# A graph layer and a mixture-of-experts layer on one core: ten tiles written out in place of loops, a new order in layer 1, and the expert sum spread over four engines

**Trace summary.** One profiled execution on the slowest core, in us unless ns is written; L12 is line 12 of the kernel. 1 busy time (PEld: TensorE's weight loads), 2 busy tenths in 40 slices (PEclk: granted clock), 3 DMA queues, 4 the chain that ended last, 5 costly groups with the idle time before them and its releaser, 6 DMA issues.

```text
span 1272.9 us, 14679 instructions
## 1 busy us (share of the span) xinstructions
PE 809.4 (64%) x3099; PEld 462.8 (36%) x3099; DVE 711.4 (56%) x1428; ACT 276.9 (22%) x527; POOL 609.1 (48%) x616
## 2 busy tenths in 40 slices
PE   0274359888877776215757465665776575867777
PEld 0142114333333232104444343443554354545433
DVE  4768556777767674237443435353546354543767
ACT  0462402222222210000212111111121121113222
POOL 6322444556565565566553536354466546630012
PEclk9777669899998897657778787787877787878979
DMA  5623655666766667665764656555576646754774
GB/s 153 216 93 117 199 162 178 204 190 195 214 178 185 194 187 245 211 175 156 216 198 140 198 157 190 165 181 157 180 215 201 179 163 191 229 148 178 273 288 205
DMA packets 116549, 238.84 MB, mean 188 GB/s; under 512 B 53600, under 2 KB 57972, under 8 KB 112651
## 3 DMA queue, kind: packets, MB, share of 16 engines
q0 software_dynamic: 46176, 149.95, 38.8%
q1 hardware_dynamic: 54536, 40.85, 10.5%
q10 hardware_dynamic: 15810, 47.74, 10.2%
HBM read 201.28 MB, written 42.63 MB: 192 GB/s over the span
## 4 chain that ended last, share of the span: by engine, by line
PE 39%; issue 26%; DVE 16%; another core or an unknown queue 7%; ACT 3%; DMA 2%; DVEq 2%; ACTq 2%; POOL 1%; SPq 1%; POOLq 0%
PE pp L1147 13%; PE pp L1158 9%; PE pp L1180 4%; PE prow L1112 4%; PE prow L1098 3%; DVE weights L915 3%; DVE mem L1488 2%; DVE acc L904 2%; PE prow L1084 1%; PE pl L1136 1%; DVE mem L579 1%; PE pl L1126 1%; DVE mem L624 1%; DVE mem L571 1%
## 5 line engine op out<-in xcount | busy, mean ns | idle before, releaser
L848 POOL DMA_INDIRECT mem<-tab,ic x524 | 535.0, 1021 | 437.9 <-issue 198.0
L969 DVE TENSOR_TENSOR acc<-acc,mem 128x512 f32<-128x512 f32 x338 | 219.3, 697 | 186.0 <-issue 90.1
L1147 PE MATMUL pp<-xnT,weights 128*128 128x128 f32 x1280 | 200.2, 313 | 115.5 <-issue 115.2
L1147 PEld LDWEIGHTS pp<-xnT,weights 128*128 128x128 f32 x1280 | 187.2, 226 | 135.6 <-issue 135.4
L1158 PE MATMUL pp<-weights,mem 128*128 128x512 f32 x320 | 150.8, 618 | 6.2 <-ACT mem L1324 5.3
L904 DVE TENSOR_TENSOR acc<-acc,pp 128x1024 f32<-128x1024 f32 x90 | 109.6, 1218 | 72.0 <-PE pp L1180 44.7
L1305 ACT ACTIVATE mem<-pp,b1T 128x128 f32<-128x128 f32 x160 | 45.7, 368 | 374.0 <-remote 260.0
L1180 PE MATMUL pp<-weights,LT 128*128 128x512 bf16 x300 | 83.1, 428 | 55.2 <-DVE acc L904 22.1
L1112 PE MATMUL prow<-weights,aggT 128*128 128x512 f32 x152 | 80.2, 677 | 47.0 <-ACT aggT L1282 43.3
L915 DVE TENSOR_TENSOR weights<-weights,mem 128x1024 f32<-128x1024 f32 x83 | 101.8, 1226 | 9.3 <-DVE weights L915 5.8
L1180 PE MATMUL pp<-weights,slots 128*128 128x512 bf16 x300 | 78.9, 409 | 26.5 <-DVE acc L904 18.7
(11 more groups left out here) (312 smaller groups left out, 825.9 us busy)
## 6 DMA issues: line engine op xcount, KB each, us to landing
yd<-mem ACTq DMA_DIRECT2D x20, 1024.0 KB
weights<-yd SPq DMA_DIRECT2D x10, 2048.0 KB, 9.8
mem<-tab,ic POOLq DMA_INDIRECT x524
weights<-in_L_ffn_W SPq DMA_DIRECT2D x9, 512.0 KB
weights<-in_L_ffn_W ACTq DMA_DIRECT2D x7, 512.0 KB
LT<-ttd ACTq DMA_DIRECT2D x5, 640.0 KB
slots<-ttd ACTq DMA_DIRECT2D x5, 640.0 KB
ic<-idxf SPq DMA_DIRECT2D x175, 1.0 KB
```

Source lines behind the costliest of these rows:

```text
L848: g.indirect_dma_start(rings[l][:, j, :], None, table, bass.IndirectOffsetOnAxis(ic[:, j:j + 1], 0)).then_inc(s_gather[j], 16)
L969: v.tensor_tensor(acc[:, side, :], acc[:, side, :], rings[l][:, bass.ds(r % SLOTS, 1), :].rearrange("p a d -> p (a d)"), ALU.max).then_inc ...
L1147: ins = t.matmul(ph[w % 2][:, b * P:b * P + P], w1s[:, e, c, f * P:f * P + P], xnT[:, c, :], start=c == 0, stop=c == C - 1)
```

**Timings so far.**

| | before |
|---|---|
| time of the profiled execution | 1274.76 us |
| span of the profiled execution | 1272.9 us |
| instructions | 14679 |
| TensorE busy (matmul) | 809.4 us, 64% |
| VectorE busy | 711.4 us, 56% |
| ScalarE busy | 276.9 us, 22% |
| GpSimd busy | 609.1 us, 48% |
| chain that ended last | PE 39%, issue 26%, DVE 16%, another core or an unknown queue 7% |
| memory traffic over the span | 192 GB/s |

**Task.**

```python
def _graph_conv_max(x, src, dst, W_rel, b, W_root):
    agg = jax.ops.segment_max(x[src], dst, num_segments=N)      # N, D = 1250, 512
    agg = jnp.where(jnp.isfinite(agg), agg, 0.0)
    return agg @ W_rel.T + b + x @ W_root.T
...
    h = jax.nn.relu(_graph_conv_max(x, src, dst, W1_rel, b1, W1_root))
    h = jax.nn.relu(_graph_conv_max(h, src, dst, W2_rel, b2, W2_root))
...
    # experts: E, F, CAP = 8, 256, 512
    probs = jax.nn.softmax(x_flat @ Wr, axis=0)
    vals, idx = jax.lax.top_k(probs.T, C)
    selected = x_flat[idx]
    h = jax.nn.gelu(jnp.einsum('ecd,edf->ecf', selected, W1) + b1[:, None, :], approximate=False)
    out_e = jnp.einsum('ecf,efd->ecd', h, W2) + b2[:, None, :]
    output = jnp.zeros_like(x_flat).at[idx.reshape(-1)].add((vals[..., None] * out_e).reshape(-1, Dd))
...
    x = x + gnn(_layernorm(x))
    x = x + ffn(_layernorm(x)[None])[0]
```

**Change tried.**

- TensorE's, VectorE's and ScalarE's loops over the tiles are replaced by ten tiles written out, in layer 1, layer 2 and the sum. The loops over gathered rows inside a tile stay.
- Layer 1 on TensorE: the tile's own root transpose and product move to its last two pairs, and the previous tile's neighbour transpose moves forward to the gap between the second and the third pair.
- Layer 1 on VectorE: the single loop over gathered pairs becomes two, in other places between the ten selected pairs; the two numbers of a tile (`lo`, `m`) are read as one.
- The expert sum: TensorE had four experts and VectorE four. Now TensorE has three, VectorE three, and two are scaled by ScalarE and added by GpSimd.

```diff
@@ constants
-NPE = 4
+NPE, NDV = 3, 3
+NAC = NX - NPE - NDV
...
@@ numbers of the gathered pairs
+        after(v, cv, n_meta1)
+        cv.do(v.scalar_tensor_tensor(both1[:, :], meta1[:, 0:NQ], 64.0, meta1[:, NQ + 1:], ALU.mult, ALU.add))
...
@@ VectorE, layer 1
                 if isinstance(q, int):
-                    lo = v.value_load(meta1[0:1, q:q + 1], min_val=0, max_val=(NQ - 1) * LCAP // 2)
-                    m = v.value_load(meta1[0:1, NQ + 1 + q:NQ + 2 + q], min_val=MINP // 2 - 2, max_val=LCAP // 2 - 2)
+                    both = v.value_load(both1[0:1, q:q + 1], min_val=MINP // 2 - 2, max_val=NQ * LCAP // 2 * 64)
                     col = cap[:, q:q + 1]
                 else:
-                    lo = v.value_load(meta1[0:1, bass.ds(q, 1)], min_val=0, max_val=(NQ - 1) * LCAP // 2)
-                    m = v.value_load(meta1[0:1, bass.ds(NQ + 1 + q, 1)], min_val=MINP // 2 - 2, max_val=LCAP // 2 - 2)
+                    both = v.value_load(both1[0:1, bass.ds(q, 1)], min_val=MINP // 2 - 2, max_val=NQ * LCAP // 2 * 64)
                     col = cap[:, bass.ds(q, 1)]
+                lo, m = both // 64, both % 64
                 if not first:
                     v.wait_ge(S["fin"], q)
                     v.sem_inc(S["apart_v"], 1)
                 pool_pair(lo + 1)
                 pe_pair(q, 2)
                 pe_pair(q, 3)
-                pool_pair(lo + 2)
+                with v.Fori(2, m // 2 + 1) as i:
+                    pool_pair(lo + i)
                 pe_pair(q, 4)
-                with v.Fori(3, m) as i:
+                pe_pair(q, 5)
+                with v.Fori(m // 2 + 1, m) as i:
                     pool_pair(lo + i)
-                pe_pair(q, 5)
-                pool_pair(lo + m)
                 pe_pair(q, 6)
                 pe_pair(q, 7)
+                pool_pair(lo + m)
+                pe_pair(q, 8)
                 pool_pair(lo + m + 1)
-                pe_pair(q, 8)
                 pe_pair(q, 9)
...
@@ VectorE, layer 2 and the loops over tiles
             def vec_tile(q):
-                first = isinstance(q, int)
+                first = q == 0
                 k = l * NQ
-                if first:
+                if isinstance(q, int):
                     lo = v.value_load(meta[0:1, q:q + 1], min_val=0, max_val=(NQ - 1) * MAXR)
                     m = v.value_load(meta[0:1, NQ + 1 + q:NQ + 2 + q], min_val=MINR - 1, max_val=RUN)
                 else:
                     lo = v.value_load(meta[0:1, bass.ds(q, 1)], min_val=0, max_val=(NQ - 1) * MAXR)
                     m = v.value_load(meta[0:1, bass.ds(NQ + 1 + q, 1)], min_val=MINR - 1, max_val=RUN)
-                col = cap[:, q:q + 1] if first else cap[:, bass.ds(q, 1)]
+                col = cap[:, q:q + 1]
...
             if l == 0:
                 vec_tile_1(0, 0)
-                with v.Fori(0, NQ // 2 - 1) as i:
-                    for u in range(2):
-                        vec_tile_1(i * 2 + (1 + u), 1 - u)
-                vec_tile_1(NQ - 1, 1)
+                for q in range(1, NQ):
+                    vec_tile_1(q, q % 2)
             else:
                 v.wait_ge(S["fin"], NQ)
                 vec_tile(0)
-                with v.Fori(1, NQ) as q:
+                for q in range(1, NQ):
                     vec_tile(q)
 
 
...
@@ TensorE
-            def neighbours_product(q):
+            def neighbours_product(q, cs=range(C)):
 
                 k = l * NQ
-                t.wait_ge(S["aTe"], k + (q + 1))
-                if l:
-                    t.wait_ge(S["h2"], q)
-                for c in range(C):
+                if cs[0] == 0:
+                    t.wait_ge(S["aTe"], k + (q + 1))
+                    if l:
+                        t.wait_ge(S["h2"], q)
+                for c in cs:
                     ins = t.matmul(pg, aggT[:, c, :], wrel[l][:, c, :], start=l == 1 and c == 0, stop=c == C - 1)
-                ins.then_inc(S["gn"], 1)
+                if cs[-1] == C - 1:
+                    ins.then_inc(S["gn"], 1)
 
...
+                def own(q, u):
+                    pairs(q, u, (8,))
+                    root(q)
+                    root_product(q, (0, 1))
+                    pairs(q, u, (9,))
+                    root_product(q, (2, 3))
+
                 def pe_tile(q, u):
                     pairs(q, u, (0, 1))
-                    root(q - 1)
+                    neighbours(q - 1)
                     pairs(q, u, (2,))
-                    root_product(q - 1, (0, 1))
+                    neighbours_product(q - 1, (0, 1))
                     pairs(q, u, (3,))
-                    root_product(q - 1, (2, 3))
-                    neighbours(q - 1)
-                    pairs(q, u, (4, 5, 6))
-                    neighbours_product(q - 1)
+                    neighbours_product(q - 1, (2, 3))
+                    pairs(q, u, (4, 5))
+                    next_root(q - 1)
+                    pairs(q, u, (6,))
+                    next_root_product(q - 1, (0, 1))
                     pairs(q, u, (7,))
-                    next_root(q - 1)
-                    pairs(q, u, (8,))
-                    next_root_product(q - 1, (0, 1))
-                    pairs(q, u, (9,))
                     next_root_product(q - 1, (2, 3))
-
-                pairs(0, 0, range(PAIRS))
-                with t.Fori(0, NQ // 2 - 1) as i:
-                    for u in range(2):
-                        pe_tile(i * 2 + (1 + u), 1 - u)
-                pe_tile(NQ - 1, 1)
-                root(NQ - 1)
-                root_product(NQ - 1, range(C))
+                    own(q, u)
+
+                pairs(0, 0, range(8))
+                own(0, 0)
+                for q in range(1, NQ):
+                    pe_tile(q, q % 2)
...
-                with t.Fori(0, NQ - 2) as q:
+                for q in range(NQ - 2):
...
@@ ScalarE
+            def own_rows(q):
+
                 a.activation(xin[:, :], big_xs[:, bass.ds(q, 1), 1, :].rearrange("p a d -> p (a d)"), ACT.Copy)\
                     .then_inc(S["rin"], 1)
                 a.wait_ge(S["rT"], q + 1)
                 a.activation(rootT[:, :, :].rearrange("p c m -> p (c m)"), pt0, ACT.Copy).then_inc(S["rTe"], 1)
+
+            def act_tile_1(q, u=None, expert=False, last=False):
                 a.wait_ge(S["aT"], q + 1)
                 a.activation(aggT[:, :, :].rearrange("p c m -> p (c m)"), pt1, ACT.Copy).then_inc(S["aTe"], 1)
                 if u is not None:
                     .then_inc(S["h"], 1)
                 a.wait_ge(S["hT"], q + 1)
                 a.activation(xnT[:, :, :].rearrange("p c m -> p (c m)"), pt1, ACT.Copy).then_inc(S["hTe"], 1)
+                background(q)
+                if expert:
+                    expert_weights(q)
                 a.wait_ge(S["rp"], q + 1)
                 a.wait_ge(S["hs"], 16 * q + 16)
                 a.activation(x2t[:, :], pl[:, :], ACT.Copy).then_inc(S["r2"], 1)
                 a.wait_ge(S["r2"], q + 1)
                 a.dma_start(rootd[bass.ds(q, 1), :, :].rearrange("a p d -> (a p) d"), x2t[:, :]).then_inc(S["hs"], 16)
+                if not last:
+                    own_rows(q + 1)
 
...
-                    if w == NW - 2 and not isinstance(q, int):
+                    if w == NW - 2 and q < NQ - 2:
                         evacuate_agg(q + 1)
...
-                with a.Fori(0, 3) as i:
-                    for u in range(2):
-                        next_selectors(i * 2 + u, u)
-                        background(i * 2 + u)
-                        act_tile_1(i * 2 + u, u)
-                        expert_weights(i * 2 + u)
-                next_selectors(6, 0)
-                background(6)
-                act_tile_1(6, 0)
-                expert_weights(6)
-                next_selectors(7, 1)
-                background(7)
-                act_tile_1(7, 1)
-                with a.Fori(NX, NQ) as q:
-                    background(q)
-                    act_tile_1(q)
+                own_rows(0)
+                for q in range(NQ):
+                    if q + 2 < NQ:
+                        next_selectors(q, q % 2)
+                    act_tile_1(q, q % 2 if q + 2 < NQ else None, expert=q < NX - 1, last=q == NQ - 1)
             else:
                 load_ahead(0)
                 evacuate_agg(0)
-                with a.Fori(0, NQ - 2) as q:
+                for q in range(NQ - 2):
                     act_tile_2(q)
...
@@ the sum over the experts
-        with a.Fori(0, UQ) as i:
+        for i in range(UQ):
             for u in range(2):
                 q = i * 2 + u
                 a.wait_ge(s_free[u], i + 1)
...
                 for e in range(NPE):
                     a.activation(dg[:, u, e, :], ident[:, :], ACT.Copy,
                                  scale=wtok[:, bass.ds(q, 1), e].rearrange("p a -> p a")).then_inc(s_dg[u], 1)
+                a.wait_ge(S["y"], q + 1)
+                a.wait_ge(s_ya[u], i * NAC + NAC)
+                for k in range(NAC):
```

(34 more changed lines are left out.)

**Forecast.** The prediction took TensorE to set layer 2's pace with unexplained idle time, and gathers as the next limit. Savings of 105 (layer 2), 8 (expert sum) and 10 (layer 1) make 123 us: 1165 us, between 1095 and 1245.

**After the run.** The edit cost 3.5% of the run time.

The changed kernel took 1317.83 us (median of 10 runs, 1309.45 to 1343.23) against 1284.26 us for the kernel before in the runs beside it: a ratio of 1.0348, with a 95% interval of 1.029 to 1.0406. Some executions are a few per cent slower whatever the kernel, so the ratio, here and in the experiments, is taken over the fast ones of both kernels alone and is not the quotient of the two medians (1.026). By it the changed kernel is slower by 3.5%. The profiled execution took 1318.97 us, with a span of 1317.2 us against 1272.9, which is 44.3 us more.

A forecast was written before the change was run, and what follows sets the result against it.

The forecast's parts named there:

- a saving of 10 us: Layer 1: TensorE's work stays and the new order moves waits; the prediction gave it 10 us saved.
- The largest term, 105 us saved in layer 2: Layer 2, tiles written out: 50 to 53 us a tile against some 67, seven tiles times 15 us, about 105 us.
- the gaps at the experts' first product and at the router: Layer 2, TensorE waiting for its own instructions: 115.2 and 20.3 us, together 135.5, taken as the price of jumping back.
- ScalarE's gaps before the GELUs: Layer 2: ScalarE stands 11.23 us before a GELU, about 75 us over seven loop tiles, also put down to jumping back.
- The limit by gathers: Layer 2: 33.8 gathers a tile at 0.96 us and 0.30 to the next make 43 us a tile, the next limit.
- one product less on VectorE saves 0.9 us a tile: Expert sum, period 4.32 us a tile: taking one of four products from VectorE saves about 0.9 us a tile, 8 in all.
- The other side: Whole kernel: longer program's instructions brought in beside gathers, gaps in every tile and layer 1, 1330 us; chance of slower 0.07.

**Why the prediction was wrong.**

**The main cause of the outcome is in layer 1: +40.8 of the 44.3 us.** There a tile's own rows make a round trip between two engines: ScalarE copies them, TensorE transposes them, ScalarE copies the result back, and TensorE multiplies it. VectorE's two loops stretch the unbroken rows of gathers that GpSimd issues, one every 1.26 us. TensorE's and ScalarE's new order puts the round trip into the tail of such a row, ahead of the tile's last pair. TensorE then waits 64.4 us for the transposed rows, where it waited 5.3. With either half put back the wait is gone: 0.7 us with the old order on TensorE and ScalarE (kernel 1284.24 us), 6.9 us with the old order on VectorE (1286.0 us). With both halves kept and a memset between pairs of gathers in layer 1 it is 6.9 us too, and the kernel takes 1279.97 us with slower gathers (1314.25 on the same chip with unspaced gathers and only ScalarE's transfers moved). So the rows of gathers hold up the round trip, and not its place alone. The prediction gave layer 1 a saving of 10 us, since TensorE's work stayed and the new order only moved waits. It did take 21.2 us of waits away at the transposes and the selected pairs, between the first and the last maximum, but it added 59.1 us at the product of the own rows. The prediction did not ask which handshakes the new order makes the last pair wait for, and what GpSimd does at that time.

**The largest term, 105 us saved in layer 2, rested on a wrong source for the gaps.** The step said: the gaps at the experts' first product and at the router are the price of jumping back in a long loop, and so are ScalarE's gaps before the GELUs. With the loops written out and nothing else changed, the gaps at the first product were 142.4 us, where they had been 115.2. With a memset between pairs of gathers in layer 2 of the changed kernel they went from 141.8 us to nothing, and so did 263.2 us of waits before the GELUs that the profile puts down to no engine of the core ("remote"); its "issue" waits there rose by 32.5 us. So they come from the gathers, issued without room between them. The Trainium skill, "Runtime: NRT & Kernel Launch", section "Instruction fetch mechanics", says that a taken branch to a place outside the fetched pages costs a stall. Such stalls are not the source here: 142.4 us of gaps stand in code without a branch between tiles. Layer 2 took 7.6 us more in the changed kernel, and not 105 less.

**The limit by gathers was never reached at its own rate.** The prediction had gathers allow 43 us a tile and counted on 50 to 53. A gather still takes 0.96 us and 0.30 to the next, but no run has gathers at this rate without the gaps. With the memset between pairs the gathers of a tile need some 60 us (16.9 pairs of 3.55 us), and there they are the limit: TensorE's gaps gone, layer 2 only 15.5 us shorter, and VectorE waiting 281.9 us for gathers over the whole run. Whether 50 us a tile can be had is open.

**The expert sum saved 3.3 us and not 8, and sharing it shows no part in that.** From the weights of the rows to the end it took 55.1 us before, 51.8 in the changed kernel and 51.2 with the tiles written out but the sum unshared, in one profile each. The step "one product less on VectorE saves 0.9 us a tile" failed because the three products that are left take 3.62 us beside GpSimd's additions and 2.32 us without them. The Trainium skill, "SBUF — State Buffer", section "Who interferes with whom", says that a VectorE instruction with two inputs in SBUF contends with a GpSimd instruction that reads SBUF. The trace agrees: 3.62 against 2.32 us.

**The other side was named with nearly the right time and the wrong reason; that its time came near is luck.** The prediction had 1330 us if the longer program starved the engines of instructions. More instructions were fetched (24 packets on the instruction queue in place of 9). But the kernel before with its tiles written out took 1278.89 us, a ratio of 1.0117 with an interval of 0.9931 to 1.0302, and its layer 1 took 310.3 us against 314.9. Its layer 2 took 598.2 us against 578.3, and 582.4 to 593.8 in the five other kernels with layer 2 written out and unspaced gathers there, so a cost of writing out in layer 2 is not excluded. It is not what made the changed kernel slow: of its 44.3 us only 7.6 lie there.

**What to carry to other kernels.**

Before a handshake between engines is moved, look at what GpSimd issues at its new place: a copy that followed its transposes at once behind a row of gathers came up to 13.4 us after them inside one. Idle time that the profile calls "issue" or "unknown" is first set against the timeline of GpSimd; room between gathers is a cheap test of it, and here slower gathers in layer 1 took 34 us off the kernel. In layer 2 the same test removed the gaps and gained the kernel nothing, since the slower gathers became the limit. Two changes of order have to be tried together and apart: here they cost layer 1 14.9 and 8.1 us alone and 45.4 together.

**What the runs showed of the hardware.**

While GpSimd issues indirect gathers in a long unbroken row, 1.26 us apart, TensorE steps slowly and what ScalarE and VectorE wait for from it comes late, though the gathers themselves keep their pace. On TensorE in layer 2 of the changed kernel it looks like this (timeline of TensorE, in a row of gathers that began at 879.4 us and ended at 902.0):

```profile
883.86 3.96 PE L1153 MATMUL pp<-xnT,weights 128*128 128x128 f32 x34
888.14 0.27 PE L1153 MATMUL pp<-xnT,weights 128*128 128x128 f32 x1 [0.32 <-issue]
889.58 0.27 PE L1153 MATMUL pp<-xnT,weights 128*128 128x128 f32 x1 [1.17 <-issue]
891.67 0.27 PE L1153 MATMUL pp<-xnT,weights 128*128 128x128 f32 x1 [1.82 <-issue]
893.84 0.37 PE L1153 MATMUL pp<-xnT,weights 128*128 128x128 f32 x1 [1.90 <-issue]
```

Thirty-four products run in 3.96 us, and then one starts every 1.4 to 2.9 us up to 903.71, with nothing to wait for that the profile shows. TensorE's clock is not the cause: the granted clock was 1.00 from 888 to 892 us, when the stepping had begun, and fell to 0.50 (1.2 GHz) only from 896 us on. With 3.55 us a pair of gathers in place of 2.52, layer 2 showed none of it, and with the same in layer 1 the round trip there was prompt.

Which resource the gathers take from the other engines is open: no run measures it. The DMA engines were not full in all of these rows: their busy share was 0.70 to 0.73 from 848 to 864 us of the kernel before, a stretch in which TensorE stepped. But it was 0.93 to 0.95 in the 8 us before that, and 1.02 and then 0.84 from 884 to 892 us of the changed kernel, where the stepping above set in. So a part of full DMA engines in the onset is not excluded; alone they do not do it, for with spaced gathers TensorE was busy throughout from 708 to 712 us at a share of 0.98.

In one tile of layer 1 of the changed kernel, with a row of 14 gathers from 375.3 us, the stall set in some nine gathers after the row began; the rows of 6 to 8 gathers in the early tiles of the kernel before passed with little harm.
